# The q, k and v products of a graph kernel, interleaved block by block

**Trace summary.** How to read it: one execution, slowest core, us unless ns; L and a number is a source line. 1 busy time by engine, 2 the same in 40 slices (tenths; PEclk the granted TensorE clock), 3 DMA queues, 4 the chain that set the end, 5 groups by cost and what they waited for, 6 DMA issues and landing times. The chain is left out here.

```text
span 2195.6 us, 35767 instructions
## 1 busy us (share of the span) xinstructions
PE 1821.6 (83%) x7998; PEld 1321.1 (60%) x7998; DVE 1641.3 (75%) x3665; ACT 755.4 (34%) x1808; POOL 1303.7 (59%) x1253
## 2 busy tenths in 40 slices
PE   3865998988884649999999999999497778777785
PEld 1422877777772118877777777777265555555553
DVE  5767877777774977777777777776797777777773
ACT  3332211111111522222222222222276666666664
POOL 3766676677663633333333343433588888888884
PEclk8878999999997769999999999999699999999997
DMA  7966676666653745655555555553677667666762
GB/s 251 311 226 198 169 182 171 173 178 169 174 163 116 236 152 178 206 202 203 202 203 202 201 201 201 201 201 151 183 207 208 203 201 215 204 202 203 205 192 76
DMA packets 285829, 423.67 MB, mean 193 GB/s; under 512 B 101092, under 2 KB 140424, under 8 KB 285784
## 3 DMA queue, kind: packets, MB, share of 16 engines
q0 software_dynamic: 61776, 184.99, 27.4%
q1 hardware_dynamic: 201480, 176.73, 26.8%
q10 hardware_dynamic: 22528, 61.45, 8.9%
HBM read 263.26 MB, written 181.42 MB: 203 GB/s over the span
## 5 line engine op out<-in xcount | busy, mean ns | idle before, releaser
L1138 POOL TENSOR_TENSOR qkv_rstd<-qkv_veps,qkv_minus_half 128x1 f32<-128x1 f32 (+1 forms) x79 | 43.5, 551 | 338.8 <-DVE qkv_veps L1265 338.8
L1196 ACT ACTIVATE qkv_x<-qkv_z,qkv_nmr,qkv_rstd 128x512 f32<-128x512 f32 (+1 forms) x79 | 64.4, 816 | 433.3 <-DVE qkv_nmr L1270 433.3
L949 ACT ACTIVATE conv_hi<-conv_total_T 128x512 fp32r<-128x512 f32 x99 | 62.5, 631 | 320.0 <-DVE conv_total_T L818 301.3
L1537 DVE SCALAR_TENSOR_TENSOR attend_z<-bank,attend_xr 128x512 f32<-128x512 f32 x99 | 68.4, 691 | 134.5 <-DMA attend_xr<-xb_dram,attend_idx_res 108.4
L683 PE MATMUL bank<-kept_identity,attend_orow 128*128 128x128 f32 x396 | 65.9, 291 | 109.9 <-DVE attend_orow L1518 109.4
L692 PE MATMUL bank<-kept_w_conv_hi,conv_hi 128*128 128x512 f32 x396 | 117.7, 419 | 46.4 <-DVE conv_pre L839 45.9
L784 POOL DMA_INDIRECT y_dram<-conv_y_row,conv_idx_out x99 | 104.1, 1051 | 81.2 <-DMA y_dram<-conv_y_row,conv_idx_out 44.0
L847 DVE SCALAR_TENSOR_TENSOR conv_y_row<-conv_pre,conv_xr 128x512 f32<-128x512 f32 x99 | 68.9, 696 | 107.6 <-issue 71.6
L475 POOL TENSOR_TENSOR stats_y_first<-stats_xs,stats_relu_row 128x512 f32<-128x512 f32 (+1 forms) x79 | 121.4, 1556 | 43.1 <-DMA y_dram<-stats_y_first 33.2
L767 POOL DMA_INDIRECT conv_xg<-in_x,conv_idx_in x99 | 109.9, 1110 | 50.6 <-issue 31.8
L1424 POOL DMA_INDIRECT attend_xr<-xb_dram,attend_idx_res x99 | 127.8, 1291 | 18.2 <-issue 18.1
(11 more groups left out here) (248 smaller groups left out, 5400.9 us busy)
## 6 DMA issues: line engine op xcount, KB each, us to landing
kv_dram<-qkv_kvo ACTq DMA_DIRECT2D x78, 512.0 KB
stats_xs<-in_x SPq DMA_DIRECT2D x78, 256.0 KB
y_dram<-stats_y_first SPq DMA_DIRECT2D x78, 256.0 KB
sums_y<-y_dram SPq DMA_DIRECT2D x78, 256.0 KB
qkv_yb<-y_dram SPq DMA_DIRECT2D x78, 256.0 KB
qkv_xc<-in_x SPq DMA_DIRECT2D x78, 256.0 KB
xb_dram<-qkv_xb SPq DMA_DIRECT2D x78, 256.0 KB
q_dram<-qkv_qo ACTq DMA_DIRECT2D x78, 256.0 KB
```

**Timings so far.**

| | before |
|---|---|
| median of three runs | 2204.1 us |
| lowest, highest | 2200.86, 2209.02 us |
| span of the profiled execution | 2195.6 us |
| PE busy | 1821.6 us (83%) |
| DVE busy | 1641.3 us (75%) |
| POOL busy | 1303.7 us (59%) |
| ACT busy | 755.4 us (34%) |
| mean granted TensorE clock | 0.936 |

**Task.**

```python
x = _layernorm(x + _L0_gnn_ref(...), axis=-1)
...
q = (s @ Wq.T + bq).reshape(M, H, Dh)
kv = (s @ Wkv.T + bkv).reshape(M, H, 2 * Dh)
...
x = _layernorm(x + _L1_gnn_ref(x, ...), axis=-1)
```

**Modification.** The three calls of `product`, one each for q, k and v, become one loop over the four blocks of rows. In a block the `hi` part is the stationary operand of six products in a row (q, k and v against W_hi, then against W_lo) and the `lo` part of three (q, k and v against W_hi). The 36 products are the same, in another order; each result's last product is now among the last three of the tile.

```diff
                         pe.wait_ge(lo_ready, s.n + 1)
                         wait_before(pe, kv_ready, s, 2)
-                        product(pe, at(pq, s), at(hi, s), at(lo, s), "q", r).then_inc(q_made, 1)
-                        product(pe, at(pk, s), at(hi, s), at(lo, s), "k", r).then_inc(k_made, 1)
-                        product(pe, at(pv, s), at(hi, s), at(lo, s), "v", r).then_inc(v_made, 1)
+                        hi_s, lo_s = at(hi, s), at(lo, s)
+                        outs = [("q", at(pq, s), q_made), ("k", at(pk, s), k_made), ("v", at(pv, s), v_made)]
+                        for k in range(KC):
+                            first, last = k == 0, k == KC - 1
+                            a_hi, a_lo = hi_s[:, k * P:k * P + r], lo_s[:, k * P:k * P + r]
+                            for name, psum, _ in outs:
+                                pe.matmul(psum[0:r, :], a_hi, split[name][0][:, k, :], start=first, stop=False)
+                            for name, psum, _ in outs:
+                                pe.matmul(psum[0:r, :], a_hi, split[name][1][:, k, :], start=False, stop=False)
+                            for name, psum, made in outs:
+                                m = pe.matmul(psum[0:r, :], a_lo, split[name][0][:, k, :], start=False, stop=last)
+                                if last:
+                                    m.then_inc(made, 1)
```

**Effect.** The kernel now needs 4.7% more time.

| | before | after |
|---|---|---|
| median | 2203.3 us | 2306.2 us |
| lowest, highest | 2200.9, 2209.0 us | 2302.9, 2315.7 us |
| span of the profiled execution | 2195.6 us | 2306.0 us |

Each median here is over four executions. The ratio is 1.047 with a 95% interval of 1.0446 to 1.0503: the kernel became 103 us slower. The forecast was slower, 2402 us, with a range from 2365 to 2440; the direction came true, and the size was about half of the forecast.

What follows compares the result with a forecast made beforehand. One ring through TensorE, VectorE and ScalarE was to bound the q, k, v stage: 8.55 + 0.69 + 1.25 + 0.82 + 0.25, 11.55 us a tile, 2.53 more, about 197 us over 78 tiles; predicted 2402 us, range 2365 to 2440.

Steps and rivals of the forecast that it cites:

- the products keep their pace and the repeated operand is loaded again: TensorE, q, k, v stage: repeated operands probably still loaded, no product removed, products staying at about 0.23 us each.
- the late q holds VectorE for 2.5 us a tile and makes one ring: q, k, v stage: VectorE, in order, stands still 2.5 us for q; two chains become one ring of 11.55 us.
- Turn and products up to q's end, 8.55 us: TensorE, q, k, v stage: q's last product, number 34 of 36, would end about 8.55 us after the turn.
- Scaled mean, 1.25 us of a ring of 11.55: VectorE, behind q's bias: scaled mean of the tile two ahead, put at 1.25 us of the 11.55 us a tile.
- Bias of q 0.69, normalization 0.82, hand-overs 0.25, together 1.76: Ring's other terms: VectorE's q bias 0.69 us, ScalarE's normalization 0.82, hand-overs between engines about 0.25.
- A clock that may fall: TensorE, idle near 3 us a tile, may see its clock fall somewhat; the range left room above for it.

**Why the prediction was right in direction and wrong in size.**

The main cause of the measured outcome, +103 us: q, whose result used to be ready after a third of a tile's products, is ready after the 34th of 36. VectorE works in order and adds q's bias ahead of the scaled mean of the tile two ahead (an operation on one column), which ScalarE's normalization and then TensorE's next turn (its transposes of the normalized tile) need. So VectorE waits for q (207.9 us in 79 waits, 2.6 us each; before it waited 4.6 us in all), and products, q's bias, scaled mean, normalization and turn become one ring, whose length is the time of a tile. A tile takes 10.39 us in place of 9.06, 104 us over the 78 distances between the 79 tiles. With the old order of the products and the late signals alone the kernel took 2308.8 us, the same as with the whole change.

- **That the products keep their pace and the repeated operand is loaded again:** right. 7998 loads and 7998 products stand in both profiles, and products start every 0.23 us in both orders.
- **That the late q holds VectorE for 2.5 us a tile and makes one ring:** right. VectorE waited 2.6 us; the old order of the products with the signals of q, k and v moved to the end of the tile took 2308.8 us; and putting the scaled mean ahead of q's bias in the changed kernel gave back about half of the loss (2257.8 us).
- **Turn and products up to q's end, 8.55 us:** 8.67 us up to the start of q's bias. Right within 0.12.
- **Scaled mean, 1.25 us of a ring of 11.55:** here the prediction failed. The term of the sum was mis-sized by 1.1 us: the operation took 0.15 us in the changed kernel. The sum took its duration before, 1.24 us, for its own cost, but nearly all of it was a hold: GpSimd's 1.3 us addition of the output bias started 0.07 us ahead of it and they ended together. The late q pushed the scaled mean out from beside that addition. 1.09 us over 78 tiles is 85 us, most of the 96 us between forecast and measurement.
- **Bias of q 0.69, normalization 0.82, hand-overs 0.25, together 1.76:** right within 0.12. From the start of q's bias to the next turn it took 1.79 us, of which 0.15 is the scaled mean. This miss and that of the products cancel, so that the ring of this tile, 10.46 us, is the forecast one less the 1.1 us of the scaled mean.
- **A clock that may fall:** it didn't; the granted clock was 1.00 in the steady stretch. TensorE's idle time a tile was put near 3 us; with the shorter ring it stood idle only 1.43 us ahead of a turn. It is no empty fear, though: in the changed kernel with GpSimd's addition made to start beside q's bias, the scaled mean took 0.7 us, the idle time grew to 1.93 us, the clock fell to 0.94 over the stage and the kernel took 2406.6 us.

Two runs show the hold. In the kernel before, with GpSimd's addition moved ahead of its inverse root, the scaled mean took 0.16 us although its input was written just before, and the kernel took 2186.6 us, 0.9% less than before. In the changed kernel, with the addition made to start beside q's bias, the scaled mean took 0.71 us and ended with the addition, though its input had been written long before. The Trainium skill, page "SBUF — State Buffer", section "Who interferes with whom", states that a VectorE instruction with two SBUF inputs contends with a GpSimd instruction that reads SBUF, and one with at most one SBUF input outside the two-port modes does not. By that rule the traces agree: the scaled mean (mean and root both in SBUF) was held for up to 1.1 us, and bias additions with one input in PSUM kept their 0.68 us beside the same kind of GpSimd addition.

**What to carry to other kernels.**

Before a duration from a trace goes into the sum of a new ring, compare it with the work it does: a one-column operation of 1.24 us, where its twin for another tile (the scaled mean of the second normalization) takes 0.16 us in the same stage, was mostly a wait in disguise here, and the change that shifted it in time changed its length. Look on the other engines for an instruction that ends at the same moment.

When results that used to be ready one after the other become ready together, look where the consumer, working in order, takes the first of them and what stands behind it; if that leads back to the producer, the delay is paid in every round. Here the new order also had no gain to set against it: loads of a repeated operand were still made (7998 loads for 7998 products), and products started every 0.23 us as before.

**What the runs showed of the hardware.**

- A scalar-tensor-tensor operation of VectorE on 128x1 elements with both tensors in SBUF lasts until a 128x512 addition of GpSimd, started 0.07 us ahead, ends: 1241 ns against 149 to 159 ns without it. With the addition started 0.57 us ahead it took 0.71 us and again ended with it.
- Loads for a repeated stationary operand were made each time: 7998 loads for 7998 products, with six and three products in a row on one operand. Products of 512 columns started every 0.23 us either way, and going to another PSUM bank at every product changed nothing.
- TensorE kept 2.4 GHz with 1.43 us of idle time in each tile of 10.4 us, and with 1.93 us in 10.95 us fell 31 times in 79 tiles to 1.2 GHz for some 3.5 us, in which products started every 0.43 us in place of 0.23.
